# Attention as one run of 768 steps, casts moved to the expert rounds, x laid out by blocks

## Chip, cores and metric

One Trainium2 chip, all 8 cores. Each core holds a quarter of the queries of one batch element (1,024 tokens) and all its keys. The metric is the device time of the slowest core in microseconds.

## The reference

```python
# x: (2, 4096, 2048) float32; 32 heads of 64, 8 key/value heads; 8 experts, one per token
x = x + attn(layernorm(x), Wq, Wk, Wv, Wo)     # rope, causal softmax(q k^T / 8) v, then Wo
# ffn of h = layernorm(x):
expert_idx = argmax(h @ router_w); score = sigmoid(max(h @ router_w))
out[token] = (silu(hs @ gate_w[e]) * (hs @ up_w[e])) @ down_w[e]     # hs = h * score
shared = (silu(h @ shared_gate_w) * (h @ shared_up_w)) @ shared_down_w
x = x + out + shared
```

## The kernel before

The kernel first projects keys and values of 4,096 tokens in 8 blocks of 512, then runs attention over 16 pairs of heads; each pair has a query block qb 0 with 16 steps of 128 keys and a qb 1 with 32. A step is two score matmuls, an exp on ScalarE into one of six slots, a mask on VectorE for 16 of the steps of each block, and two value matmuls issued LAG = 3 steps later; between them PE projects the next pair's queries from a slab of Wq. After each block PE runs the last three value steps before the next block's scores, and VectorE copies both sums out (evict). Then come the output projection, the shared expert, and the routed experts: 16 rounds of gate and up (NC1) and 8 of down (NC2), each over 15 blocks of 128 slots and with eight weight tiles loaded into a ring. One GpSimd DMA queue issues all weight loads, which convert float32 to bfloat16 on the way; it also issues "casts", copies of expert weight tiles to bfloat16 in DRAM, so that a later load reads half as much. At most two casts are in flight, and each pair's Wq slab stands behind the casts of earlier pairs in that queue.

Of the kernel before, what the change touches and what calls it, by code (L numbers as in the profile page):

```python
# [7 lines left out]
F32 = mybir.dt.float32  # L8
# [7 lines left out]
D = 2048  # L16
T = 4096
NT = 1024
# [3 lines left out]
NPAIR = 16  # L22
LAG = 3
NP = 6
KB = 1024
NE = 8
NSB = 15
# [6 lines left out]


CAST_KEYS = {3: 1, 4: 2, 5: 1, 6: 2, 7: 1, 8: 1}
CAST_PAIR = 5
CAST_LAST = 3
CAST_SHARED = (1, 4, 7, 10, 13)
N_CAST = sum(CAST_KEYS.values()) + CAST_PAIR * (NPAIR - 1) + CAST_LAST + len(CAST_SHARED)  # L40

N_CAST1 = N_CAST - NE * NC2
CASTS = [(cc, ex) for cc in range(NC1) for ex in sorted((0, 4, 2, 6, 1, 5, 3, 7)[
# [6 lines left out]
class Mem:  # L50


    def __init__(self, nc):
        def din(name, shape, dtype):
            return nc.dram_tensor(name, shape, dtype, kind="ExternalInput").ap()

        self.d_xbt = din("xbt", [D, T], F32)
        self.d_xot = din("xot", [D, NT], F32)
        self.d_wq = din("wq_l", [16, 128, 16, 128], F32)
        self.d_wk = din("wk_l", [128, 16, 512], F32)  # L60
        self.d_wv = din("wv_l", [128, 16, 512], F32)
# [196 lines left out]
def gp_program(e, m, S):  # L258
# [13 lines left out]
    for n in range(NBLK + 2):  # L272
        if n == 1:
            e.dma_start(out=m.wk_sb.rearrange("p (c m) -> p c m", c=NDC), in_=m.d_wk).then_inc(S["wk"], 16)
            e.dma_start(out=m.wv_sb.rearrange("p (c m) -> p c m", c=NDC), in_=m.d_wv).then_inc(S["wv"], 16)
        if n >= 3:

            e.wait_ge(S["vp"], 4 * (n - 2))
        src = m.d_xbt[:, n * BT:(n + 1) * BT] if n < NBLK else m.d_xot[:, (n - NBLK) * BT:(n - NBLK + 1) * BT]
        e.dma_start(out=m.xring[(n + 1) % 3].rearrange("p (c t) -> p c t", c=NDC),  # L280
                    in_=src.rearrange("(c p) t -> p c t", p=128)).then_inc(S[f"x{(n + 1) % 3}"], 16)
        for j in range(CAST_KEYS.get(n, 0)):
            cast()
    e.dma_start(out=m.rw_sb, in_=m.d_rw).then_inc(S["rwl"], 16)
    def casts_beside(pair, count):

        for j in range(count):
            e.wait_ge(S["sc"], 48 * pair + 8 * j + 1)
            cast()

# [2 lines left out]
    for pair in range(NPAIR):  # L293
        if pair >= 2:
            e.wait_ge(S["qp"], 2 * (pair - 1))
        e.dma_start(out=m.wqslab[pair % 2].rearrange("p (c m) -> p c m", c=NDC),
                    in_=m.d_wq[pair]).then_inc(S[f"wq{pair % 2}"], 16)
        if pair == 11:

            e.wait_ge(S["sc"], 48 * 8)  # L300
            load_wo(e, m, S, 2, 0, NDC, "wo2")

            load_wo(e, m, S, 3, 10, NDC, "wo4")
        if pair >= 2:
            casts_beside(pair - 2, CAST_PAIR)
    casts_beside(NPAIR - 2, CAST_PAIR)

    e.wait_ge(S["qp"], 2 * NPAIR - 1)
    load_wo(e, m, S, 0, 0, NDC, "wo0")
    e.wait_ge(S["qp"], 2 * NPAIR)  # L310
    load_wo(e, m, S, 1, 0, NDC, "wo1")
    casts_beside(NPAIR - 1, CAST_LAST)

    e.wait_ge(S["cs"], 2 * NPAIR)
    load_wo(e, m, S, 3, 0, 10, "wo3")
# [49 lines left out]
        rows(b)  # L365


    e.wait_ge(S["cast0"], 16 * ((N_CAST + 1) // 2))
    e.wait_ge(S["cast1"], 16 * (N_CAST // 2))
    def load(cc, ex):  # L370

        if cc == 0:
# [17 lines left out]
    for cc in range(NC1 + NC2):  # L390
        for ex in range(1, NE):
            load(cc, ex)
            if ex == 3 and cc > NC1 + 1:
                gather_rows(e, m, S, cc - NC1 - 2)
        if cc + 1 < NC1 + NC2:
            load(cc + 1, 0)
    gather_rows(e, m, S, NC2 - 2)
    gather_rows(e, m, S, NC2 - 1)

# [7 lines left out]
def gather_rows(e, m, S, c):  # L407

    for j in range(3):
        e.wait_ge(S[f"ys{j}"], 16 * (c + 1))  # L410
    if c >= 2:
        e.wait_ge(S[f"yo{c % 2}"], 16 * (c // 2))
    else:
        e.wait_ge(S["bk"], NSB * NC1)
    for i in range(8):
        e.indirect_dma_start(m.yg[c % 2][:, i * 256:(i + 1) * 256], None, m.d_yc[c],  # L416
                             bass.IndirectOffsetOnAxis(ap=m.idx[:, i:i + 1], axis=0)
                             ).then_inc(S[f"ga{c % 2}"], 16)
# [90 lines left out]
def pe_program(e, m, S):  # L509
    def mm(out, lhsT, rhs, start, stop):  # L510
        return e.matmul(out, lhsT, rhs, start=start, stop=stop, skip_group_check=True)  # L511
# [86 lines left out]
            q_part(0, th, c)  # L598
        q_rotate(0, th)

    n_sc = n_mk = 0
    for pair in range(NPAIR):
        kch = (3 - pair // 4) * T
        qs = m.qslot[pair % 2]
        for qb in range(2):
            blk = 2 * pair + qb
            nk = 16 * (qb + 1)
            first = n_sc
            e.wait_ge(S["q34"], blk + 1)
            for g in range(nk + LAG):  # L610
                if g < nk:
                    lo = max(0, 32 * g - 512 * qb)
                    sc = m.ps_sc[n_sc % 2]
                    if n_sc >= 2:
                        e.wait_ge(S["ex"], n_sc - 1)
                    mm(sc[:, lo:512], m.k_sb[0:64, kch + g * 128: kch + (g + 1) * 128],
                       qs[0:64, qb * 512 + lo:(qb + 1) * 512], True, True)
                    mm(sc[:, 512 + lo:1024], m.k_sb[64:128, kch + g * 128: kch + (g + 1) * 128],
                       qs[64:128, qb * 512 + lo:(qb + 1) * 512], True, True).then_inc(S["sc"], 1)
                    n_sc += 1  # L620
                a = g - LAG
                if a >= 0:
                    lo = max(0, 32 * a - 512 * qb)
                    P = m.pslot[(first + a) % NP]
                    if a >= 16 * qb:
                        n_mk += 1
                        e.wait_ge(S["mk"], n_mk)
                    else:
                        e.wait_ge(S["ex"], first + a + 1)
                    if a == 0 and blk >= 1:  # L630
                        e.wait_ge(S["cev"], blk)
                    v0 = a * 768 + (pair // 4) * 192
                    mm(m.ps_ca[:, lo:512], m.v_sb[:, v0:v0 + 128], P[:, lo:512], a == 0, a == nk - 1)
                    mm(m.ps_cb[:, lo:512], m.v_sb[:, v0 + 64:v0 + 192], P[:, 512 + lo:1024],
                       a == 0, a == nk - 1).then_inc(S["av"], 1)
                if pair + 1 < NPAIR:
                    if g < 16:
                        q_part(pair + 1, qb, g)
                    if qb == 1 and g == 4:
                        q_rotate(pair + 1, 0)  # L640
                    if qb == 1 and g == 20:
                        q_rotate(pair + 1, 1)


    def turn(k, src, group):
# [100 lines left out]


    e.wait_ge(S["eb"], 1)
    place = []
    for b in range(NSB):  # L750
        r = e.alloc_register(f"place{b}")
        e.reg_load(r, m.eblk[0:1, b:b + 1])
        place.append(r)


    at = e.alloc_register("step_at")
    whole = e.lower_ap(m.places[:, 0:256])


    odd = []  # L760
    for b in range(NE):
        r = e.alloc_register(f"odd{b}")
        e.reg_load(r, m.eblk[0:1, 16 + b:17 + b])
        odd.append(r)

    def block(n, b, rows):

# [31 lines left out]
    for cc in range(NC1 + NC2):  # L799
        if cc == NC1:  # L800
            turn_h(NSB * NC1 - 2)
            turn_h(NSB * NC1 - 1)
            e.wait_ge(S["hv"], 4 * NC1)
        for b in range(NSB):
            n = NSB * cc + b
            if b < NE:

                if b == 0 and cc % 2 == 1:
                    e.wait_ge(S["rg8"], 16 * (cc // 2 + 1))
                elif b == 0:  # L810
                    e.wait_ge(S["rg0"], 16 * (4 + cc // 2))
                else:
                    e.wait_ge(S[f"rg{b}"], 16 * (4 + cc))
            if cc < NC1:
                if n >= 4:
                    e.wait_ge(S["ev"], n - 3)
                block(n, b, xs)
                if n >= 2:
                    turn_h(n - 2)
            else:  # L820
                k = n - NSB * NC1
                if k >= 4:
                    e.wait_ge(S["ye"], k - 3)
                block(n, b, m.hT)
# [146 lines left out]
def dve_program(e, m, S):  # L971
# [109 lines left out]
    for pair in range(NPAIR):  # L1081
        for qb in range(2):
            blk = 2 * pair + qb
            if qb == 1:
                evict(blk - 1)
                if blk >= 2:
                    divide(blk - 2)
                divide(blk - 1)
                if pair + 1 < NPAIR:
                    q_rope(pair + 1, 0)  # L1090
            elif blk >= 1:
                evict(blk - 1)
            for v in range(16):
                n = 48 * pair + (0, 32)[qb] + v
                P = m.pslot[n % NP].rearrange("p (h q) -> p h q", h=2)[:, :, 32 * v:32 * v + 32]
                e.wait_ge(S["ex"], n + 1)
                e.tensor_tensor(P, P, mk2, ALU.mult).then_inc(S["mk"], 1)  # L1097
                if qb == 1 and v == 6 and pair + 1 < NPAIR:
                    q_rope(pair + 1, 1)
    evict(2 * NPAIR - 1)  # L1100
# [251 lines left out]
```

## Time and profile before

| | before |
|---|---|
| measured time, median of 3 | 2893.04 us (2882.21 to 2931.3) |
| profiled execution: time, span | 2907.35 us, 2905.8 us |
| PE, ACT, DVE busy | 2309.9, 973.5, 929.7 us |
| exp into the slots, busy | 617.6 us in 768 instructions |
| PE idle before ps_q, ended by the Wq slab | 54.1 us |
| PE idle before ps_w, ended by wo_sb | 61.5 us |
| one cast of wdn_l, issue to landing | 19.4 us, median of 64 |
| one direct load of wgu_l, issue to landing | 25.6 us, median of 101 |
| share of the DMA queue software_dynamic | 78.1% of 16 engines' span |

The span is that of the slowest core. Busy times of an engine are over the whole span, and those of PE are modelled; the idle times are those of PE just before an instruction of the group, put down to what ended them. The software_dynamic queue is the one that GpSimd fills with weight loads and casts. In time, key and value projection run until about 364 us, attention from about 440 to 1233 us, the output projection and routing until about 1500 us, the shared expert until about 1765 us, the rounds of gate and up until about 2560 us, and those of down to the end.

### The profile page before, as it was taken

What the parts mean: (1) busy time and instruction counts of PE and PEld (TensorE: products, weight loads), DVE (VectorE), ACT (ScalarE), POOL (GpSimd) and SP (SyncE); (2) the same over time, 40 slices, a digit from 0 to 9 for tenths busy, and PEclk for the clock granted to TensorE, in tenths of its full rate; (3) what the DMA queues carried; (4) which work ended last, traced back from release to release, by engine and by line L of the source; (5) the groups of instructions that cost most, each with busy time, mean ns of one, the idle gap of its engine ahead of it and who ended that gap; (6) DMA issues with size and microseconds to landing.
All of it is one profiled execution on the core that took longest, in us unless ns stands there. A gap on an engine that the chain in (4) does not pass through costs nothing.

```text
span 2905.8 us, 45337 instructions; the slowest of 8 cores (2883.7 to 2905.8 us)
## 1 busy us (share of the span) xinstructions
PE 2309.9 (79%) x14050; PEld 1268.7 (44%) x14050; DVE 929.7 (32%) x1566; ACT 973.5 (34%) x1385; POOL 269.7 (9%) x432
## 2 busy tenths in 40 slices
PE   1999979999985888469969997676867677797785
PEld 0444423333221222134434686554655555575563
DVE  5666645765653565325201121010101101000000
ACT  1333358988875787212111101111111111111110
POOL 0000000000000000000201100010100000013322
PEclk8999989999987998789989999788788878899887
DMA  9477569999999999974787797889888988889996
GB/s 139 64 109 109 80 76 117 111 113 114 113 117 122 113 115 111 151 179 136 116 140 138 169 229 146 161 157 190 148 174 163 173 163 165 179 295 317 320 323 224
DMA packets 113475, 456.21 MB, mean 157 GB/s; under 512 B 13712, under 2 KB 68624, under 8 KB 79888
## 3 DMA queue, kind: packets, MB, share of 16 engines
q0 software_dynamic: 65056, 380.18, 78.1%
q1 hardware_dynamic: 48208, 73.12, 7.9%
q8 instruction: 144, 2.36, 0.3%
q14 instruction: 67, 0.55, 0.1%
HBM read 676.62 MB, written 140.53 MB: 281 GB/s over the span
## 4 chain that ended last, share of the span: by engine, by line
DMA 48%; PE 40%; issue 5%; another core or an unknown queue 3%; POOL 2%; ACT 2%; DVE 1%; POOLq 0%; ACTq 0%; DVEq 0%; SPq 0%
DMA cast_dram<-wdn_l 18%; DMA places<-wgu_l 17%; PE ps_w L511 15%; PE ps_w L776 13%; DMA places<-cast_dram 4%; DMA cast_dram<-wgu_l 4%; PE ps_v L511 4%; PE ps_k L511 2%; POOL yg L416 2%; DMA wqslab<-wq_l 1%; DMA xrow<-xln_dram,slot_sb 1%; PE ps_ssq L511 1%; DMA xown<-xbt 1%; PE ps_sum L511 1%
## 5 line engine op out<-in xcount | busy, mean ns | idle before, releaser
L776 PE MATMUL ps_w<-places,xsT 128*128 x3840 | 562.6, 302 | 217.8 <-DMA places<-wgu_l 196.8
L877 ACT ACTIVATE pslot<-ps_sc,consts_sb 128x1024 bf16<-128x1024 f32 (+15 forms) x768 | 617.6, 854 | 151.9 <-PE ps_sc L511 136.6
L776 PEld LDWEIGHTS ps_w<-places,xsT 128*128 128x128 bf16 x3840 | 406.2, 106 | 355.2 <-issue 247.2
L956 ACT ACTIVATE sl<-ps_w,slot_sb 128x128 f32<-128x128 f32 x240 | 88.2, 367 | 766.5 <-PE ps_w L776 766.5
L1212 DVE SCALAR_TENSOR_TENSOR h<-ps_w,slot_sb,sl 128x128 bf16<-128x128 f32 x240 | 84.1, 351 | 716.4 <-ACT sl L956 716.4
L776 PE MATMUL ps_w<-places,hT 128*128 x1920 | 260.0, 290 | 64.0 <-issue 30.5
L511 PE MATMUL ps_sc<-qslot,k_sb 64*128 64x512 bf16 (+15 forms) x1536 | 258.3, 330 | 28.5 <-ACT pslot L877 23.0
L511 PE MATMUL ps_ca<-pslot,v_sb 128*128 128x512 bf16 (+15 forms) x768 | 249.0, 328 | 27.0 <-DVE pslot L1097 24.8
L511 PE MATMUL ps_q<-xown,wqslab 128*128 128x512 bf16 x512 | 201.4, 404 | 65.1 <-DMA wqslab<-wq_l 54.1
L776 PEld LDWEIGHTS ps_w<-places,hT 128*128 128x128 bf16 x1920 | 197.9, 103 | 126.0 <-issue 79.4
L511 PE MATMUL ps_cb<-pslot,v_sb 128*128 128x512 bf16 (+15 forms) x768 | 242.7, 320 | 0.0
L511 PE MATMUL ps_w<-xlnT,places 128*128 128x512 bf16 x1024 | 226.0, 382 | 0.0
L511 PEld LDWEIGHTS ps_sc<-qslot,k_sb 64*128 64x128 bf16 x1536 | 82.3, 93 | 302.7 <-issue 299.2
L1097 DVE TENSOR_TENSOR pslot<-pslot,cmask_sb 128x64 bf16<-128x64 bf16 x512 | 92.7, 191 | 313.8 <-ACT pslot L877 313.6
L511 PE MATMUL ps_w<-wo_sb,ctx_sb 128*128 128x512 bf16 x512 | 117.8, 392 | 61.5 <-DMA wo_sb<-wo_l 61.5
L511 PEld LDWEIGHTS ps_w<-xlnT,places 128*128 128x128 bf16 x1024 | 100.3, 99 | 120.0 <-issue 3.8
L967 ACT COPY yst<-ps_w 128x256 f32<-128x256 f32 x120 | 44.1, 373 | 279.8 <-PE ps_w L776 215.5
L511 PEld LDWEIGHTS ps_ca<-pslot,v_sb 128*128 128x128 bf16 x768 | 74.0, 96 | 139.3 <-issue 112.6
L387 POOL DMA_DIRECT2D places<-wgu_l x101 | 53.3, 528 | 763.1 <-PE ps_w L776 627.9
L1217 DVE TENSOR_TENSOR yg<-yg,rs 128x2048 f32<-128x2048 f32 x8 | 18.3, 2293 | 324.5 <-DMA yg<-yc_dram,idx 324.5
L511 PE MATMUL ps_w<-places,hsT 128*128 128x256 bf16 x1024 | 112.3, 273 | 0.9 <-DVE hsT L1190 0.9
L511 PEld LDWEIGHTS ps_q<-xown,wqslab 128*128 128x128 bf16 x512 | 51.3, 100 | 129.6 <-issue 97.2
(131 smaller groups left out, 2046.9 us busy)
## 6 DMA issues: line engine op xcount, KB each, us to landing
places<-wgu_l POOLq DMA_DIRECT2D x101, 1024.0 KB, 25.6
places<-cast_dram POOLq DMA_DIRECT2D x91, 1024.0 KB, 20.6
cast_dram<-wdn_l POOLq DMA_DIRECT2D x64, 1024.0 KB, 19.4
cast_dram<-wgu_l POOLq DMA_DIRECT2D x27, 1024.0 KB, 18.9
places<-sgu_l POOLq DMA_DIRECT2D x16, 1024.0 KB, 23.3
yc_dram<-yst SPq DMA_DIRECT2D x24, 640.0 KB, 21.8
xown<-xbt POOLq DMA_DIRECT2D x5, 2048.0 KB, 24.0
wqslab<-wq_l POOLq DMA_DIRECT2D x16, 512.0 KB, 21.3
```

The costliest lines, as they stand in the source:

```text
L387: e.dma_start(out=m.ring[p], in_=src).then_inc(S[f"rg{p}"], 16)
L416: e.indirect_dma_start(m.yg[c % 2][:, i * 256:(i + 1) * 256], None, m.d_yc[c], bass.IndirectOffsetOnAxis(ap=m.idx[:, i:i + 1], axis=0)).th ...
L511: return e.matmul(out, lhsT, rhs, start=start, stop=stop, skip_group_check=True)
L776: t = e.add_instruction(mybir.InstMatmult(name=e.bass.get_next_instruction_name(), ins=[w, x], outs=[out], start_tensor_calc=c == 0, stop_ ...
L877: e.activation(m.pslot[n_ex % NP].rearrange("p (h q) -> p h q", h=2)[:, :, lo:512], m.ps_sc[n_ex % 2].rearrange("p (h q) -> p h q", h=2)[: ...
L956: e.activation(m.sl[n % 4], m.ps_w[n % 4][:, 0:128], AF.Silu, scale=score[:, 2 * b + 1:2 * b + 2]).then_inc(S["es"], 1)
L967: e.copy(m.yst[b // 5][:, (b % 5) * 256:(b % 5 + 1) * 256], m.ps_w[(NSB * NC1 + n) % 4][:, 0:256]).then_inc(S["ye"], 1)
L1097: e.tensor_tensor(P, P, mk2, ALU.mult).then_inc(S["mk"], 1)
L1212: e.scalar_tensor_tensor(m.h[n % 4], m.ps_w[n % 4][:, 128:256], score[:, 2 * b + 1:2 * b + 2], m.sl[n % 4], ALU.mult, ALU.mult).then_inc(S ...
L1217: e.tensor_tensor(m.yg[c % 2], m.yg[c % 2], m.rs[c % 2], ALU.add).then_inc(S["fa"], 1)
```

## The change

The casts beside attention go from 78 (five beside each of 15 pairs, then three) to 65 (five and four by turns beside 14 pairs, then two and none). The casts beside the shared expert go from 5 to 7, and 14 new ones run beside the rounds 1 to 14 of gate and up, one after the load of the next round's tile 0. In all there are 94 casts instead of 91; of the gate and up tiles 30 instead of 27 come from DRAM in bfloat16. The wait for all casts moves to the start of the down rounds. Attention on PE becomes one loop over 768 steps: the scores of the next block start while the last three value steps of the block before are still to come. VectorE evicts the sums of the previous qb 1 behind the first mask of a pair instead of ahead of it. The second block of x is loaded ahead of Wv instead of behind it, and x lies in DRAM by blocks, so that each partition's row of a block is contiguous. The register loads of PE move into round 0.

```diff
--- before
+++ after
@@ cast schedule
-CAST_PAIR = 5
-CAST_LAST = 3
-CAST_SHARED = (1, 4, 7, 10, 13)
-N_CAST = sum(CAST_KEYS.values()) + CAST_PAIR * (NPAIR - 1) + CAST_LAST + len(CAST_SHARED)
+CAST_PAIR = [5, 4] * 7 + [2, 0]
+CAST_SHARED = (2, 4, 6, 8, 10, 12, 14)
+CAST_ROUND = range(1, NC1 - 1)
+N_BEFORE = sum(CAST_KEYS.values()) + sum(CAST_PAIR) + len(CAST_SHARED)
+N_CAST = N_BEFORE + len(CAST_ROUND)
@@ inputs (the host lays them out in the new order)
-        self.d_xbt = din("xbt", [D, T], F32)
-        self.d_xot = din("xot", [D, NT], F32)
+        self.d_xbt = din("xbt", [NBLK, 128, NDC * BT], F32)
+        self.d_xot = din("xot", [2, 128, NDC * BT], F32)
@@ gp_program, the loop over blocks of x
         if n == 1:
             e.dma_start(out=m.wk_sb..., in_=m.d_wk).then_inc(S["wk"], 16)
+        if n >= 3:
+            e.wait_ge(S["vp"], 4 * (n - 2))
+        src = m.d_xbt[n] if n < NBLK else m.d_xot[n - NBLK]
+        e.dma_start(out=m.xring[(n + 1) % 3], in_=src).then_inc(S[f"x{(n + 1) % 3}"], 16)
+        if n == 1:
             e.dma_start(out=m.wv_sb..., in_=m.d_wv).then_inc(S["wv"], 16)
-        if n >= 3:
-            e.wait_ge(S["vp"], 4 * (n - 2))
-        src = m.d_xbt[:, n * BT:(n + 1) * BT] if n < NBLK else m.d_xot[:, ...]
-        e.dma_start(out=m.xring[(n + 1) % 3].rearrange("p (c t) -> p c t", c=NDC),
-                    in_=src.rearrange("(c p) t -> p c t", p=128)).then_inc(S[f"x{(n + 1) % 3}"], 16)
@@ gp_program, attention
-    casts_beside(NPAIR - 1, CAST_LAST)
@@ gp_program, rounds of the experts
-    e.wait_ge(S["cast0"], 16 * ((N_CAST + 1) // 2))
-    e.wait_ge(S["cast1"], 16 * (N_CAST // 2))
+    e.wait_ge(S["cast0"], 16 * ((N_BEFORE + 1) // 2))
+    e.wait_ge(S["cast1"], 16 * (N_BEFORE // 2))
...
+        if cc + 1 == NC1:
+            e.wait_ge(S["cast0"], 16 * ((N_CAST + 1) // 2))
+            e.wait_ge(S["cast1"], 16 * (N_CAST // 2))
         if cc + 1 < NC1 + NC2:
             load(cc + 1, 0)
+        if cc in CAST_ROUND:
+            cast()
@@ pe_program, attention
-    for pair in range(NPAIR):
-        for qb in range(2):
-            first = n_sc
-            e.wait_ge(S["q34"], blk + 1)
-            for g in range(nk + LAG):     # scores for g < nk, values for g - LAG
...
+STEPS = [(p, qb, g) for p in range(NPAIR) for qb in range(2) for g in range(16 * (qb + 1))]
+    for n in range(len(STEPS) + LAG):
+        if n < len(STEPS):
+            scores(n)
+        if n >= LAG:
+            values(n - LAG)
+        if n < len(STEPS):
+            pair, qb, g = STEPS[n]
+            if pair + 1 < NPAIR:
+                if g < 16:
+                    q_part(pair + 1, qb, g)
+                if qb == 1 and g == 4:
+                    q_rotate(pair + 1, 0)
+                if qb == 1 and g == 20:
+                    q_rotate(pair + 1, 1)
@@ pe_program, experts: the 15 + 8 register loads (places) move from one batch ahead
@@ of the rounds into round 0, each just before its block's matmuls
+            if cc == 0:
+                e.reg_load(place[b], m.eblk[0:1, b:b + 1])
+                if b >= 7:
+                    e.reg_load(odd[b - 7], m.eblk[0:1, 9 + b:10 + b])
@@ dve_program, attention
-            elif blk >= 1:
-                evict(blk - 1)
             for v in range(16):
                 ...
                 e.tensor_tensor(P, P, mk2, ALU.mult).then_inc(S["mk"], 1)
+                if qb == 0 and v == 0 and blk >= 1:
+                    evict(blk - 1)
```

## Rows read from the trace of the kernel before

**Rows 1.** Stretches: us, busy of each engine, granted clock, DMA share, GB/s
```profile
0.00:72.00 72.00, 11.43 (x32) 4.05 (x32) 37.29 (x18) 9.06 (x4) 4.98 (x9) 0.83 0.99 139
...
580.00:800.00 220.00, 201.44 (x1089) 67.43 (x1088) 136.08 (x234) 187.97 (x239) 13.17 (x26) 0.96 1.01 114
800.00:1020.00 220.00, 166.21 (x880) 54.69 (x878) 107.72 (x197) 152.44 (x196) 12.15 (x24) 0.85 1.00 117
...
1985.00:1990.00 5.00, 4.44 (x38) 3.61 (x36) 0.70 (x2) 0.74 (x2) 0.00 (x0) 0.83 0.29 111
```

**Rows 2.** Chain that ended last: start us, us, what
```profile
900.08 18.34 DMA cast_dram<-wdn_l
918.92 17.14 DMA cast_dram<-wdn_l
...
1848.53 33.95 DMA places<-wgu_l
1898.23 31.53 DMA places<-wgu_l
```

More of the change, by code:

```diff
@@ L274, in gp_program @@
             e.dma_start(out=m.wk_sb.rearrange("p (c m) -> p c m", c=NDC), in_=m.d_wk).then_inc(S["wk"], 16)
-            e.dma_start(out=m.wv_sb.rearrange("p (c m) -> p c m", c=NDC), in_=m.d_wv).then_inc(S["wv"], 16)
         if n >= 3:
             e.wait_ge(S["vp"], 4 * (n - 2))
-        src = m.d_xbt[:, n * BT:(n + 1) * BT] if n < NBLK else m.d_xot[:, (n - NBLK) * BT:(n - NBLK + 1) * BT]
-        e.dma_start(out=m.xring[(n + 1) % 3].rearrange("p (c t) -> p c t", c=NDC),
-                    in_=src.rearrange("(c p) t -> p c t", p=128)).then_inc(S[f"x{(n + 1) % 3}"], 16)
+        src = m.d_xbt[n] if n < NBLK else m.d_xot[n - NBLK]
+        e.dma_start(out=m.xring[(n + 1) % 3], in_=src).then_inc(S[f"x{(n + 1) % 3}"], 16)
+        if n == 1:
+            e.dma_start(out=m.wv_sb.rearrange("p (c m) -> p c m", c=NDC), in_=m.d_wv).then_inc(S["wv"], 16)
         for j in range(CAST_KEYS.get(n, 0)):
@@ L284, in gp_program, with casts_beside @@
     e.dma_start(out=m.rw_sb, in_=m.d_rw).then_inc(S["rwl"], 16)
-    def casts_beside(pair, count):
-        for j in range(count):
+    def casts_beside(pair):
+        for j in range(CAST_PAIR[pair]):
             e.wait_ge(S["sc"], 48 * pair + 8 * j + 1)
@@ L304, in gp_program @@
         if pair >= 2:
-            casts_beside(pair - 2, CAST_PAIR)
-    casts_beside(NPAIR - 2, CAST_PAIR)
+            casts_beside(pair - 2)
+    casts_beside(NPAIR - 2)
     e.wait_ge(S["qp"], 2 * NPAIR - 1)
@@ L599, in pe_program @@
         q_rotate(0, th)
-    n_sc = n_mk = 0
-    for pair in range(NPAIR):
-        kch = (3 - pair // 4) * T
-        qs = m.qslot[pair % 2]
-        for qb in range(2):
-            blk = 2 * pair + qb
-            nk = 16 * (qb + 1)
-            first = n_sc
-            e.wait_ge(S["q34"], blk + 1)
-            for g in range(nk + LAG):
[L611 to L642, printed above, removed]
@@ new lines, in scores @@
+    def scores(n):
+        pair, qb, g = STEPS[n]
+        lo = max(0, 32 * g - 512 * qb)
+        qs, sc = m.qslot[pair % 2], m.ps_sc[n % 2]
+        keys = (3 - pair // 4) * T + g * 128
+        if g == 0:
+            e.wait_ge(S["q34"], 2 * pair + qb + 1)
+        if n >= 2:
+            e.wait_ge(S["ex"], n - 1)
+        mm(sc[:, lo:512], m.k_sb[0:64, keys:keys + 128],
+           qs[0:64, qb * 512 + lo:(qb + 1) * 512], True, True)
+        mm(sc[:, 512 + lo:1024], m.k_sb[64:128, keys:keys + 128],
+           qs[64:128, qb * 512 + lo:(qb + 1) * 512], True, True).then_inc(S["sc"], 1)
@@ new lines, in values @@
+    def values(n):
+        pair, qb, g = STEPS[n]
+        blk, last = 2 * pair + qb, 16 * (qb + 1) - 1
+        lo = max(0, 32 * g - 512 * qb)
+        P = m.pslot[n % NP]
+        if g >= 16 * qb:
+            e.wait_ge(S["mk"], 32 * pair + g + 1)
+        else:
+            e.wait_ge(S["ex"], n + 1)
+        if g == 0 and blk >= 1:
+            e.wait_ge(S["cev"], blk)
+        v0 = g * 768 + (pair // 4) * 192
+        mm(m.ps_ca[:, lo:512], m.v_sb[:, v0:v0 + 128], P[:, lo:512], g == 0, g == last)
+        mm(m.ps_cb[:, lo:512], m.v_sb[:, v0 + 64:v0 + 192], P[:, 512 + lo:1024],
+           g == 0, g == last).then_inc(S["av"], 1)
@@ L645, in turn @@
+    for n in range(len(STEPS) + LAG):
[4 more added lines that the diff above has]
+        if n < len(STEPS):
+            pair, qb, g = STEPS[n]
+            if pair + 1 < NPAIR:
[5 more added lines that the diff above has]
+                    q_rotate(pair + 1, 1)
     def turn(k, src, group):
@@ L748, in pe_program @@
     e.wait_ge(S["eb"], 1)
[L749 to L753, printed above, removed]
+    place = [e.alloc_register(f"place{b}") for b in range(NSB)]
     at = e.alloc_register("step_at")
     whole = e.lower_ap(m.places[:, 0:256])
[L760 to L764, printed above, removed]
+    odd = [e.alloc_register(f"odd{b}") for b in range(NE)]
     def block(n, b, rows):
@@ L1327 @@
         b, jj = c // 4, c % 4
-        xbt = np.ascontiguousarray(x[b].T)
-        xot = np.ascontiguousarray(x[b, jj::4, :].T)
+        xbt = np.ascontiguousarray(x[b].T.reshape(16, 128, NBLK, BT).transpose(2, 1, 0, 3)).reshape(NBLK, 128, -1)
+        xot = np.ascontiguousarray(x[b, jj::4, :].T.reshape(16, 128, 2, BT).transpose(2, 1, 0, 3)).reshape(2, 128, -1)
         own = np.arange(NT) * 4 + jj
```

## Prediction

> Attention is bound by the DMA queue. Its DMA share is full from 580 to 1020 us [rows 1], and the chain of waits runs from cast to cast; two are in flight and a step of the chain is about 18.8 us from start to start, so a cast costs 9.4 us of the queue [rows 2]. At first PE still keeps pace, with 1089 matmuls in 220 us; later, short of the Wq slab, it does 880 in the same time at a granted clock of 0.85 instead of 0.96 [rows 1].
>
> Thirteen casts leave attention: 13 x 9.4 = 122 us less for the queue. The next limit is PE with ScalarE. Had the stretch at 800 us kept the early rate, it would have taken 178 us for its 880 matmuls, and by that rate the whole of attention is some 110 us shorter. The run without drains gives a little more, since 32 blocks no longer end in three value steps alone. I take 105 us for attention and the wait for Wo behind it. At the start, everything up to 72 us is transfer, of x, Wk, x and Wv [rows 1]; with Wv behind the second x, the keys start about 15 us earlier.
>
> What is given back lies in the rounds of gate and up. Their chain is a load of 32 to 34 us in each round of 50 us [rows 2], and the queue rests for about 5 us in each, as at 1985 us, where its share is 0.29 [rows 1]. A cast of 9.4 us fills that rest and pushes the next loads back by some 4 us: 14 x 4 = 56 us, less about 8 us for three more tiles in bfloat16. The other parts are small.
>
> Sum: 2893 - 105 - 15 + 48 = 2821 us.
>
> The strongest way to the other side: the casts in the rounds hide nothing, and cost 14 x 9.4 = 132 us at low clock, while attention gives only 80 us because ScalarE's exps and the masks hold the pace; then the time is about 2930 us.
>
> I predict 2820 us, between 2765 and 2880 us: faster by over 2% with 0.62, within 2% with 0.33, slower by over 2% with 0.05.

## The result, and the profile after

| | before | after |
|---|---|---|
| measured time, median | 2893.04 us | 2860.84 us (2856.89 to 2862.25) |
| ratio after to before | | 0.990, 95% interval 0.9879 to 0.9922 |
| profiled execution, slowest core | 2905.8 us | 2859.2 us |
| PE idle before ps_q, ended by the Wq slab | 54.1 us | none in the list |
| PE idle before ps_w, ended by wo_sb | 61.5 us | 10.8 us |
| PE idle before ps_w, ended by a load of wgu_l | 196.8 us | 229.3 us |
| granted clock of PE, median of the dies | 0.895, 0.898 | 0.897, 0.899 |

The change makes the kernel faster by 1.0%, or 32 us, where 73 us were forecast. The whole change, measured again later, gave a ratio of 0.982 (0.9755 to 0.988), there 2880.9 against 2931.8 us.

The traces of both kernels, cut at the same instructions, tell where the time went. Each entry is the difference of the medians over the eight cores, in us; the last column is the kernel with the casts put back, from the experiments. An exp here is one of the 768 exps of attention, and a normalised tile is one of those that follow the output projection. The first exp stands at 400.6 us before the change, not at about 440, where the list of stages puts the start of attention.

| stretch | before | after | difference | casts put back |
|---|---|---|---|---|
| start to the last stored values | 363.4 | 361.3 | -2.1 | 363.1 |
| start to the first exp | 400.6 | 398.9 | -1.7 | 400.6 |
| first to last exp | 780.2 | 758.9 | -21.3 | 787.3 |
| last exp to first normalised tile | 89.6 | 31.9 | -57.7 | 84.1 |
| to the first expert block | 496.1 | 491.9 | -4.2 | 491.1 |
| first to last block of gate and up | 788.3 | 821.0 | +32.7 | 788.6 |
| to the end | 344.5 | 337.1 | -7.4 | 345.0 |
| sum (second line on) | 2899.3 | 2839.7 | -59.6 | 2896.7 |

The sum is larger than 32 us for two reasons. The slowest core, which sets the time, stands 19.5 us above the median core in the profiled execution after the change and 6.5 us in that before; and the profiled execution before took 2907 us, 14 us above the median of its times. The small spread of 6.5 us is that of one execution: in 16 later ones of the kernel before the slowest core stood 9 to 33 us above the median one, and in three of the whole change 9 to 16 us (13 to 20 us in the five that the median above is of). So the record doesn't show that the change spreads the cores.

The stretches of the kernel after (us, then busy us of PE, PEld, DVE, ACT and POOL, the granted clock, DMA share, GB/s), which answer to the first three of [rows 1]:

```profile
0.00:72.00 72.00, 28.75 (x114) 11.80 (x114) 34.89 (x8) 17.24 (x6) 3.08 (x9) 0.89 0.94 152
580.00:800.00 220.00, 195.43 (x1054) 62.97 (x1053) 122.31 (x237) 182.95 (x234) 12.62 (x25) 0.92 0.91 111
800.00:1020.00 220.00, 195.86 (x1033) 61.84 (x1032) 133.55 (x229) 185.37 (x230) 13.75 (x27) 0.93 1.01 120
```

From 800 us on PE does 1033 matmuls where it did 880: it no longer starves. But from 580 us it does 1054 instead of 1089, and its clock is 0.92 instead of 0.96, although no DMA holds it up. The pairs show the same (first exp to the next pair's first exp, median core): before, the first eight took 44.5 to 46.6 us and the later ones 50.5 to 69.1; after, nearly all take exactly 47.8 us. (The last pair, with no query projection beside it, takes 41 to 43 us in either.) The relief is real, and a new brake has come with it.

What PE waited for in the whole execution, first before and then after (line waited for, us in total, times, longest):

```profile
PE ps_w L511 <- DMA wo_sb<-wo_l: 61.5, 3, 28.5
PE ps_q L511 <- DMA wqslab<-wq_l: 54.1, 7, 26.1
...
PE ps_ca L511 <- DVE pslot L1097: 24.8, 49, 1.3
```

```profile
PE ps_w L777 <- DMA places<-wgu_l: 229.3, 73, 5.4
...
PE ps_ca L519 <- DVE pslot L1100: 42.1, 32, 1.8
...
PE ps_ca L519 <- DVE cb L1068: 24.8, 30, 1.0
...
PE ps_w L519 <- DMA wo_sb<-wo_l: 10.8, 1, 10.8
```

The wait for the Wo load fell by 50.7 us and that for the Wq slabs is gone. The wait for VectorE's masks rose from 24.8 to 42.1 us, and the wait for its evict (cb) is new.

The rounds of gate and up, by the chain of waits after, answer to [rows 2]; then two slices of a round of the kernel after, those about its smallest DMA share, which answer to the last of [rows 1]:

```profile
1876.85 35.33 DMA places<-wgu_l
1929.98 35.76 DMA places<-wgu_l
```

```profile
1965.00:1970.00 5.00, 3.92 (x20) 2.81 (x21) 0.00 (x0) 0.20 (x1) 0.00 (x0) 0.50 1.25 251
1970.00:1975.00 5.00, 5.00 (x41) 4.19 (x40) 0.77 (x3) 1.14 (x4) 0.77 (x2) 0.85 0.48 67
```

The rounds 2 to 15 now take 52.5 us on average instead of 50.6 (median core), and the load in the chain 35 us instead of 32 to 34. The queue's rest has shrunk by half or more: in this round the shares of the emptiest slice and of the one after it are 0.48 and 0.97, where they were 0.29 and 0.61, and over all the rounds the share is 1.00 (1725 to 2500 us) instead of 0.87 (1800 to 2550 us before). Here the forecast's picture holds.

### The profile page after: what moved, and what is told of

Its sections match the earlier page's. It is cut to its first block, busy times and chain, and to the rows that moved or that the text cites. A ratio compares the mean times of both kernels' runs of the same rounds, so it can differ in the third digit from the quotient of the medians.

```text
span 2859.2 us, 45332 instructions; the slowest of 8 cores (2831.3 to 2859.2 us)
## 1 busy us (share of the span) xinstructions
PE 2320.9 (81%) x14050; PEld 1266.2 (44%) x14050; DVE 925.4 (32%) x1566; ACT 985.2 (34%) x1385; POOL 265.3 (9%) x435
## 4 chain that ended last, share of the span: by engine, by line
PE 49%; DMA 25%; DVE 11%; issue 8%; ACT 4%; another core or an unknown queue 1%; POOL 1%; SPq 0%; DVEq 0%; ACTq 0%; POOLq 0%
DMA places<-wgu_l 18%; PE ps_w L519 15%; PE ps_w L777 14%; PE ps_v L519 4%; PE ps_sc L519 4%; PE ps_ca L519 3%; DVE rc L1077 3%; ACT pslot L882 3%; DVE rc L1076 3%; PE ps_q L519 3%; DMA yc_dram<-yst 2%; PE ps_cb L519 2%; DMA places<-cast_dram 2%; PE ps_k L519 2%; DMA xrow<-xln_dram,slot_sb 1%
## 5 line engine op out<-in xcount | busy, mean ns | idle before, releaser
L777 PE MATMUL ps_w<-places,xsT 128*128 x3840 | 571.2, 309 | 247.0 <-DMA places<-wgu_l 229.3
L882 ACT ACTIVATE pslot<-ps_sc,consts_sb 128x1024 bf16<-128x1024 f32 (+15 forms) x768 | 627.1, 848 | 102.3 <-PE ps_sc L519 83.4
L777 PEld LDWEIGHTS ps_w<-places,xsT 128*128 128x128 bf16 x3840 | 414.6, 109 | 381.4 <-issue 274.7
L519 PE MATMUL ps_ca<-pslot,v_sb 128*128 128x512 bf16 (+15 forms) x768 | 258.0, 336 | 66.9 <-DVE pslot L1100 42.1
L519 PE MATMUL ps_sc<-qslot,k_sb 64*128 64x512 bf16 (+15 forms) x1536 | 265.0, 339 | 15.8 <-ACT pslot L882 12.4
L519 PE MATMUL ps_cb<-pslot,v_sb 128*128 128x512 bf16 (+15 forms) x768 | 252.8, 329 | 0.0
L972 ACT COPY yst<-ps_w 128x256 f32<-128x256 f32 x120 | 44.5, 372 | 276.6 <-PE ps_w L777 195.0
L519 PE MATMUL ps_w<-wo_sb,ctx_sb 128*128 128x512 bf16 x512 | 113.6, 383 | 11.0 <-DMA wo_sb<-wo_l 10.8
L519 PEld LDWEIGHTS ps_w<-places,hsT 128*128 128x128 bf16 x1024 | 100.7, 99 | 19.6 <-issue 7.3
```

Source lines behind the costliest of these rows:

```text
L777: t = e.add_instruction(mybir.InstMatmult(name=e.bass.get_next_instruction_name(), ins=[w, x], outs=[out], start_tensor_calc=c == 0, stop_ ...
L882: e.activation(m.pslot[n_ex % NP].rearrange("p (h q) -> p h q", h=2)[:, :, lo:512], m.ps_sc[n_ex % 2].rearrange("p (h q) -> p h q", h=2)[: ...
L972: e.copy(m.yst[b // 5][:, (b % 5) * 256:(b % 5 + 1) * 256], m.ps_w[(NSB * NC1 + n) % 4][:, 0:256]).then_inc(S["ye"], 1)
```

## What held the pairs at 47.8 us: reading one pair

Here is VectorE in one pair of the kernel after, from the evict of the pair's first block to the first masks of its second (start us, us, engine, line, operation, and the idle time before):

```profile
558.88 0.69 DVE L1067 COPY ca<-ps_ca 128x512 f32<-128x512 f32 x1 [2.05 <-PE ps_cb L519]
559.49 0.68 DVE L1068 COPY cb<-ps_cb 128x512 f32<-128x512 f32 x1
560.20 3.35 DVE L1076 RECIPROCAL rc<-ca 64x512 f32<-64x512 f32 x1
563.56 3.35 DVE L1077 RECIPROCAL rc<-cb 64x512 f32<-64x512 f32 x1
...
568.50 3.35 DVE L1076 RECIPROCAL rc<-ca 64x512 f32<-64x512 f32 x1
571.86 3.35 DVE L1077 RECIPROCAL rc<-cb 64x512 f32<-64x512 f32 x1
...
578.19 0.69 DVE L1061 TENSOR_TENSOR qslot<-t3h,t4h 128x512 bf16<-128x512 f32 x1 [0.17 <-DVE t4h L1057]
578.80 0.39 DVE L1100 TENSOR_TENSOR pslot<-pslot,cmask_sb 128x64 bf16<-128x64 bf16 x3
```

And PE at the end of it: the scores of step 35, then the value matmul of step 32:

```profile
576.94 0.35 PE L519 MATMUL ps_sc<-qslot,k_sb 64*128 64x416 bf16 x2
579.13 0.58 PE L519 MATMUL ps_ca<-pslot,v_sb 128*128 128x512 bf16 x1 [1.84 <-DVE pslot L1100]
```

The same two places with the attention put back (first experiment below):

```profile
550.99 0.69 DVE L1065 COPY ca<-ps_ca 128x512 f32<-128x512 f32 x1 [0.45 <-PE ps_cb L519]
...
570.92 0.28 DVE L1100 TENSOR_TENSOR pslot<-pslot,cmask_sb 128x64 bf16<-128x64 bf16 x2
```

```profile
570.88 0.35 PE L519 MATMUL ps_sc<-qslot,k_sb 64*128 64x416 bf16 x2
571.25 0.38 PE L519 MATMUL ps_ca<-pslot,v_sb 128*128 128x512 bf16 x1
```

Step numbers count a pair's 48 steps from 0, so step 16 is the first of the second block; the steps 16 to 31 have no mask, and step 32 is the first of that block for whose mask PE waits. In both kernels VectorE needs 19.9 us from the evict to the first mask (558.88 to 578.80, and 550.99 to 570.92): two copies, two divides with four reciprocals of 3.35 us, and the rope of the next queries. With the attention put back, the evict comes 19.9 us ahead of the scores of step 35 (550.99 to 570.88), and the mask is there just when PE asks for it. In the one run it comes only 18.1 us ahead (558.88 to 576.94), because the scores of the next block and its query projection now stand between the last value matmuls that the evict waits for. The chain had no slack, so PE waits 1.84 us. This pair is no exception: over the pairs 3 to 11 (counted from one) of all cores the median lead of the evict is 18.1 us in the whole change and 19.8 us in the kernel before and with the attention put back, and the median wait at step 32 is 1.84 against 0.07 us.

The granted clock in slices of 2 us (us, PE busy, granted clock, DMA share, GB/s) shows the second part of the bill, first behind the wait and then at the end of the pair:

```profile
576.00:578.00 2.00, 1.25 (x6) 1.00 1.62 180
578.00:580.00 2.00, 0.86 (x2) 0.73 0.68 82
580.00:582.00 2.00, 2.00 (x8) 0.50 0.89 106
582.00:584.00 2.00, 2.00 (x12) 0.92 1.37 164
...
586.00:588.00 2.00, 1.29 (x10) 1.00 0.75 139
588.00:590.00 2.00, 1.90 (x15) 0.79 0.53 107
590.00:592.00 2.00, 2.00 (x12) 0.50 0.00 0
```

Behind the wait the clock is at its lower level, 1.2 GHz instead of 2.4 (half clock, for short), and it falls once more just ahead of the next pair's start: 6.8 us at that level in nearly every pair. With the attention put back, most pairs have 0 to 3 us of it. From first to last exp it is 123 us in the whole change, 58 us with the attention put back, and 125 us in the kernel before, there some 100 of them in the last eight pairs, where PE waited for the Wq slab.

## The experiments

The experiments were measured later than the result, all on one chip; the record doesn't say on which chip the result stands. The kernel before, measured beside them, took 2919 us (for the first three and the casts), 2932 us (for the first block's drain and the whole change) and 2905 us (for the layout), so a bare time is best compared with one measured beside it. It was mostly the slowest core that moved: the median core of the kernel before stayed at 2894 to 2909 us, 2899.3 us in the first trace.

### The attention put back

```diff
-    for n in range(len(STEPS) + LAG): scores(n); values(n - LAG); ...
+    for pair in range(NPAIR):
+        for qb in range(2): ...            # the loop of before, a drain in each block
@@ dve_program
+            elif blk >= 1:
+                evict(blk - 1)
-                if qb == 0 and v == 0 and blk >= 1:
-                    evict(blk - 1)
```

> The changed kernel with attention put back as it was: on PE each block ends in its last three value steps alone, and VectorE evicts ahead of the first mask of a pair. Casts, the layout of x and the rest stay changed. Theory A (the one run delays the evict of a pair's first block by three full steps, VectorE's two divides then end too late for the mask of step 32, PE waits and its clock drops to half): pairs take 44.5 to 45.5 us instead of 47.8, attention about 40 us less, the time 2815 to 2830 us. Rival B (the 47.8 us are the price of something that the attention loop doesn't set, such as the casts' traffic or the exps): pairs stay within 0.5 us of 47.8 and the time stays at 2855 to 2865 us.

Measured: 2850.82 us, ratio to before 0.9757 (0.9731 to 0.9784). Pairs took 44.5 to 45.5 us but for the first and three late ones, and attention from first to last exp 727.3 us, 31.6 us less than with the change whole, where about 40 were expected. Rival B falls: the attention code sets the pace. The bare time lies above the 2815 to 2830 us that were expected, but so does that of the kernel before above its first one. The whole change, repeated later on this chip, took 2880.9 us, 30 us more. By the ratios it is only 18 us, since the kernel before stood higher then too (2932 us), but the median cores, which hardly moved for the kernel before, bear the 30 us out: 2830 to 2834 us here against 2859 to 2865 us.

### Only PE's loop put back

```diff
-    for n in range(len(STEPS) + LAG): ...
+    for pair in range(NPAIR): ...          # as above; the evict stays behind the first mask
```

> The changed kernel with only PE's attention loop put back; VectorE still evicts behind the first mask of a pair. Theory A (the loop on PE is what delays VectorE's work): pairs take 44.5 to 45.5 us. Rival A2 (the evict behind the first mask is what holds PE): pairs stay at 47 to 48 us.

Measured: 2842.47 us in one run; first to last exp 728.8 us, pairs 44.7 to 46.1 us but for the first and two late ones. The evict behind the first mask costs next to nothing beside this loop (1.5 us between two single traces); rival A2 falls.

### The reciprocals of one divide left out

```diff
 if blk >= 2:
-    divide(blk - 2)
+    divide(blk - 2)      # without its two reciprocals
 divide(blk - 1)
```

> The changed kernel, one run of 768 steps kept, with the two reciprocals of one of the two divides that VectorE does in the middle of each pair left out (so half of the heads' sums are divided by another block's sums); this takes 6.7 us off VectorE between the evict and the mask of step 32. Theory A: the wait of 1.8 us before the value matmuls of step 32 is gone, and the stretch of half clock behind it, so pairs take 44.5 to 46 us. Rival D (the order of narrow and full matmuls in the one run lowers the clock and the pace by itself): pairs stay above 47 us.

Measured: 2856.81 us in one run; first to last exp 734.7 us, the median pair 46.1 us. Half of theory A holds. PE's waits in attention are now these:

```profile
PE ps_ca L519 <- DVE cb L1068: 19.2, 27, 1.0
PE ps_ca L519 <- DVE pslot L1101: 18.7, 20, 1.4
```

The wait for masks falls from 42 to 19 us, with all of the 1.8 us waits at step 32 gone: over the pairs 3 to 11 the mask now comes 17.1 us behind the evict, inside the 18.1 us that the one run leaves. But the half clock doesn't go: it is 119 us over attention, against 123. It has moved: behind step 32 it fell from 4.7 to 1.5 us a pair, and in the steps 0 to 6 it rose from 2.2 to 5.0 us. Cut by steps, the pairs 3 to 11 (counted from one, as everywhere here) show where each kernel spends its time (us from exp to exp, median core):

| steps | 0 to 6 | 6 to 16 | 16 to 22 | 22 to 32 | 32 to 48 | pair |
|---|---|---|---|---|---|---|
| attention put back | 5.87 | 8.24 | 6.48 | 10.69 | 13.50 | 44.8 |
| whole change | 7.05 | 7.45 | 6.99 | 10.78 | 15.54 | 47.8 |
| reciprocals left out | 7.97 | 7.45 | 6.99 | 10.78 | 12.85 | 46.1 |

The late divides cost 2 us behind step 32. Another microsecond, net of what the steps 6 to 16 gain, is lost at the block ends themselves (steps 0 to 6 and 16 to 22), and that the divides, which end behind them, don't explain.

### The first block's drain put back

```diff
     for n in range(len(STEPS) + LAG):
+        if n < len(STEPS) and STEPS[n][1:] == (1, 0):
+            while n_av < n:
+                values(n_av)
+                n_av += 1
         if n < len(STEPS):
             scores(n)
-        if n >= LAG:
-            values(n - LAG)
+        if n_av <= n - LAG:
+            values(n_av)
+            n_av += 1
```

> The changed kernel, with PE draining again at one of the two kinds of block ends alone: the last three value steps of a pair's first block come ahead of the scores of its second block; the end of the second block still runs on into the next pair. Theory A1 (what costs is the late evict ahead of VectorE's two divides, and all else follows from PE's wait at step 32): pairs take 44.5 to 45.5 us, the wait for the mask of step 32 and nearly all of the half clock are gone, and the time is 30 us or more below the whole change. Theory A2 (both block ends cost, each by the full-width work put between the last narrow value steps and by PE's wait for the evict): pairs take 45.8 to 47 us, a stretch of half clock stays at the start of each pair, and the time is 12 to 28 us below the whole change.

Measured: 2853.41 us, ratio 0.9733 (0.9684 to 0.9783), 27.5 us below the whole change measured beside it, which is in the range of A2; first to last exp 732.3 us against 757.2. The pairs 8 to 12 took 44.3 to 44.5 us with no half clock at all, as A1 has it; the early ones 45.1 to 47.2 us with 2 to 10 us of half clock, as A2 has it. One late pair took 50.7 us, with a wait for the Wq slab. From 780 to 1000 us, this kernel first and the whole change second:

```profile
780.00:1000.00 220.00, 198.14 (x1092) 66.44 (x1091) 137.58 (x240) 189.63 (x243) 12.69 (x25) 0.98 1.01 118
```

```profile
780.00:1000.00 220.00, 196.58 (x1059) 63.22 (x1059) 126.09 (x229) 184.90 (x232) 13.19 (x26) 0.93 0.99 116
```

So the end of a pair's first block, ahead of the two divides, holds 25 of the some 30 us. The end of the second block costs little or nothing where the clock stays up. Neither theory holds whole. Why the clock falls in some pairs and not in others is left open.

### The casts put back

```diff
-CAST_PAIR = [5, 4] * 7 + [2, 0]
-CAST_SHARED = (2, 4, 6, 8, 10, 12, 14)
-CAST_ROUND = range(1, NC1 - 1)
+CAST_PAIR = [5] * 15 + [3]
+CAST_SHARED = (1, 4, 7, 10, 13)
+CAST_ROUND = range(0)
@@
     load_wo(e, m, S, 1, 0, NDC, "wo1")
+    casts_beside(NPAIR - 1)
```

> The changed kernel with only the cast schedule put back: five casts beside 15 pairs and three beside the last, five beside the shared expert, none in the rounds, 91 in all. Theory C (the moved casts free the Wo load behind attention, some 58 us, and the Wq slabs, and cost about 33 us in the rounds): the way from the last exp to the first normalised tile goes from 32 back to about 85 us, late pairs take 50 to 52 us, the rounds of gate and up take about 790 instead of 821 us, and the time is 2895 to 2925 us. Rival E (the rounds give back all that attention gained by fewer casts): the time stays at 2850 to 2870 us.

Measured: 2915.89 us, ratio to before 1.0003 (0.9976 to 1.003). Theory C holds, and all of the gain is gone: what is left of the change (one run, layout, order of the loads, register loads) is worth nothing beside the old casts. PE's waits show the two costs of the old schedule back again:

```profile
PE ps_w L520 <- DMA wo_sb<-wo_l: 58.7, 3, 28.9
...
PE ps_q L520 <- DMA wqslab<-wq_l: 27.6, 4, 19.0
```

The pairs 3 to 11 still take 47.5 to 48.0 us with five casts each, so the casts don't set that pace; the late ones take 50.6 to 66.9 us. The rounds 2 to 15 take 50.1 us on average, where the whole change, repeated on this chip, takes 53.1: a cast costs its round 3.0 us. From first to last block of gate and up it is 788.6 us against 834.5, so 46 us, where the first two traces showed 33.

### The whole change again

> The whole change again, unaltered, in one call with the kernel before, so that it stands on one chip with the next run. If the reading so far holds, pairs take 47.8 us, the rounds of gate and up stand 2 to 3 us each above those of the kernel with the casts put back, and the ratio to before is between 0.985 and 0.993. If it comes out at 0.98 or less, the 3% that putting the attention back seemed to be worth was in part a difference between chips.

Measured: 2880.9 us, ratio 0.9818 (0.9755 to 0.988), median core 2865.3 us. The ratio lies below the 0.985 to 0.993 that were expected, though not at 0.98 or less. Pairs took 47.8 us and first to last exp 757.2 us, 30 us more than with the attention put back on the same chip, so the first experiment's 30 us are no difference between chips.

### The layout of x put back

```diff
-        self.d_xbt = din("xbt", [NBLK, 128, NDC * BT], F32)
+        self.d_xbt = din("xbt", [D, T], F32)
@@ gp_program; the second block still ahead of Wv
-        src = m.d_xbt[n] ...
+        src = m.d_xbt[:, n * BT:(n + 1) * BT] ...
```

> The whole change with only the layout of x in DRAM put back (columns of 512 out of rows of 4,096, so runs of 2 KB); the second block of x still comes ahead of Wv. Theory F (the blocks' long contiguous rows let the small table loads of SyncE's queue starve on the shared DMA engines): the first x takes 31 us again instead of 18.6, but the sine table of block 0 lands within 15 us and VectorE's wait of 29 us for it is gone; the last values of the projection are stored at 345 to 356 us instead of 361. Rival G (the starving comes from the order of x and Wv, or the layout costs nothing): VectorE still waits over 15 us for the table, and the last values come at 358 us or later.

Measured: 2861.0 us in one run, beside 2904.72 us in one run of the kernel before. The last values are stored at 350.3 us on the median core, 11 us earlier than with the layout and 13 us earlier than before; VectorE's wait for the sine table is gone from its list. Theory F holds. How much of the 11 us reaches the end isn't shown, as the whole change was not measured beside it. The one line of the kernel after that tells it:

```profile
DVE crk L1012 <- DMA sk_sb<-srepk: 29.0, 1, 29.0
```

The two DMA queues from 2 to 60 us (packets, MB, share of 16 engines), first of the kernel after, then of this run:

```profile
q0 software_dynamic: 621, 9.13, 97.5%
q1 hardware_dynamic: 892, 0.20, 2.9%
```

```profile
q0 software_dynamic: 4436, 8.15, 98.8%
q1 hardware_dynamic: 1298, 0.47, 4.5%
```

The loads of x and weights in q0 move as 15 KB packets on average in one (9.13 MB in 621) and as 1.8 KB packets in the other, and the small table loads of q1 get 0.20 MB through instead of 0.47. The Trainium skill, page "DMA: Bandwidth & Descriptors", section "Queues, rings and completion order", says that each DMA engine goes round the queues packet by packet and drains a whole packet before it turns to the next queue. The traces fit this: beside the longer packets of the one queue the loads of the other took longer. No run changed the packets alone, so the layout is shown as the cause, and the packets as the reason are argued.

## Why the prediction was off: the right sign, and less than half the size

The forecast was 2820 us, 73 us below before, with the sum: 105 us gained in attention and in the wait for Wo, 15 us at the start, 48 us given back in the rounds. The kernel took 2860.84 us against 2893.04, so 32 us less; a later repeat of both gave 51 us less.

**The main cause of the gain is the moved casts.** With the cast schedule alone put back, the kernel stood at 1.0003 of the time before (0.9976 to 1.003). Thirteen casts fewer beside attention freed the queue in two places. From the last exp of attention to the first tile that is normalised behind the output projection it took 31.9 us instead of 89.6, because the loads of Wo no longer wait their turn behind so many casts in the one queue (PE's wait for them fell from 61.5 to 10.8 us). And the late pairs of heads lost their wait for the Wq slab (54.1 us before, none after). This part was read rightly from the full DMA share and the chain of casts, and so was its size: with the casts moved but the attention loop left as it was, first exp to first normalised tile took 759.9 us, 110 us less than before, against 105 forecast; 53 us of them lay between the exps and 57 us behind.

**The step that failed: "The run without drains gives a little more".** The forecast took 105 us for attention and the wait for Wo; in the whole change this stretch gave 79 us (869.8 to 790.8). The prediction counted the three value steps that end each block alone (the drain) as lost time on PE and looked no further. That drain served VectorE. It finished the sums early, and from there VectorE needs 19.9 us (two copies, four reciprocals of 3.35 us, the rope) until the mask that PE wants at step 32. With the drain that mask came just in time. In the one run of 768 steps the copy of the sums (evict) came 1.8 us later against the last scores that PE issues ahead of that mask's value matmul, PE waited 1.84 us for the mask, and its granted clock lay at 1.2 GHz for 6.8 us of nearly every pair. A pair took 47.8 us instead of about 44.7. The attention code put back (PE's loop and the place of the evict) gave 31.6 us from first to last exp, 727.3 against 758.9, and some 30 us of the time, by the median cores 2830 to 2834 against 2859 to 2865 us. PE's loop put back alone gave 30.1 of the 31.6 us. With the drain put back only at the end of each pair's first block, 25 us came back. Taking two of the four reciprocals away took only 1.7 us off a pair: it removed the wait, but not the half clock, which moved to the start of the next pair. So the late evict is shown as the cause of the wait; why the clock falls, and what the rest of the 3 us a pair is, stays open. The prediction's own rival had come near: it gave attention only 80 us, held by ScalarE's exps and the masks. The masks did hold it in part, though not by their own pace but by the divides ahead of them.

**The start: 15 us forecast, 2 measured.** The order of the loads did what was forecast. With the second block of x ahead of Wv and the old layout, PE began the keys at 62.4 us instead of 75.7 (median core), and the last values were stored 13 us earlier than before. The blocked layout took it away again. It made the first x land in 18.6 us instead of 31 and the keys begin at 50.6 us, but beside it the small table loads on the same 16 DMA engines came late, VectorE waited 29 us for the sine table of the first block, and PE stood still for 20.7 us in the middle of the keys. The forecast put the layout at nothing: it names it nowhere.

**The rounds: 48 us forecast, 33 measured (46 in the later runs).** The mechanism was right: the cast that is added to each round fills the short rest of the queue and pushes the next loads back, the share of the slice at rest rose from 0.29 to 0.48, and a round takes 2 to 3 us longer. The 4 us that were put on each were somewhat too much.

**What else stands between the sum and the time.** By the median cores of the two first traces the change is worth 60 us, by the measured times 32. After the change the slowest core lies 19.5 us above the median one instead of 6.5, and the profiled run before lies 14 us above its own median. These 27 us belong to the executions that were compared, not to the change: in later ones the kernel before spread as widely. By the median cores of those later ones the change is worth about 40 us (from about 2902 to 2863 us); 13 us of the difference between 60 and 40 lie in the rounds. So the record supports a gain between 32 and 60 us. The stretches behind attention and in the down rounds, 4 and 7 us shorter in the first traces, were not tested, nor were the register loads on their own.

## What to carry to other kernels

A drain at a block's end looks like idle time on the busiest engine, but it may be what starts another engine's long serial work early. Before taking it out, add up that work from its release to the moment it is needed, and compare it with the distance in the trace: here 19.9 us of work stood in a window of 19.9 us. And when background copies share a queue with loads that the kernel waits for, look at what stands right behind them where the stage ends: 58 of the 60 us that the median core gained lay between the last exp and the first normalised tile, where PE waits for the Wo loads. Whether the last few casts ahead of those loads would have been enough to move was not tested.

## What the runs showed of the hardware that was not expected

Small waits of PE went with more lost time than their length. One wait of 1.84 us and one of about 1 us in each pair went with 6.8 us at half of the clock, while in the kernel before a pair whose longest wait was 1.0 us, 3.2 us of waits in all, kept full speed throughout. That the waits alone bring the clock down isn't shown: with all of the 1.84 us waits gone, 119 of 123 us at half of the clock stayed.

A faster layout can slow a neighbour. The first load of x, with rows contiguous for 32 KB, finished in 18.6 us instead of 31, and at the same time small loads in the other queue went from 3 to 20 us (the rotation matrix, 32 KB) and from 15 to over 65 us (the sine table of the first block, 128 KB).
